# Normalisation moved between the tiles of the next stage, a rebuilt last layer, and a 64 by 50 histogram in a graph kernel

## The chip, the cores and the metric

The kernel runs on one core of a Trainium2 chip. A core has a matrix engine (PE, also TensorE), a vector engine (DVE), a scalar engine (ACT), a general engine (POOL), a queue engine that issues transfers (SP), and 16 DMA engines. Each engine works off its own list of instructions in order; they meet at semaphores. The metric is the device time of one execution in microseconds (us); lower is better.

## The reference

Four graph layers run over 3125 nodes with 128 features and 53125 edges sorted by target. Behind each layer stands a layer normalisation:

```python
def _layernorm(x, axis=-1, eps=1e-05):
    m = jnp.mean(x, axis=axis, keepdims=True)
    v = jnp.var(x, axis=axis, keepdims=True)
    return (x - m) / jnp.sqrt(v + eps)
...
    x = _layernorm(x + _L0_gnn_ref(x, src, dst), axis=-1)
    x = _layernorm(x + _L1_gnn_ref(x, edge_index), axis=-1)
    x = _layernorm(x + _L2_gnn_ref(x, edge_index, edge_type_4, ...), axis=-1)
    x = _layernorm(x + _L3_gnn_ref(x, edge_attr_128, edge_index, ...), axis=-1)
```

The first layer averages over neighbours and needs the number of edges of every node (`deg`). The second is a hyperbolic scan over the edges. The third is an attention over four edge types: it multiplies x with four matrices and gathers rows of these products. The fourth sums edge attributes per node and puts them, beside x, through two dense layers: `relu([x, agg] @ W1 + b1) @ W2 + b2`.

## The kernel before

The nodes lie in 25 tiles of 128 (`NTILE`), and five tiles make a group (`G` = 5, `NGRP` = 5). `X`, `RES`, `O` and `ATT` hold 25 x 128 f32 values in each of the 128 partitions. The program is a row of stages. Each stage is a block in which every engine has its own list, and at its end all engines meet at a barrier; what a stage saves is therefore not taken up by the next. Inside a stage the code is written out by hand for each engine: the order in the text is the order on the engine, and a `wait_ge` holds up everything behind it on that engine. `Steps.link` issues a DVE instruction and lets the next DVE instruction wait for its end; `Steps.go` issues without that wait.

Four places matter here.

The histogram (lines 337 to 392) counts the edges of each node. The target's low seven bits and its tile number are turned into one-hot rows by DVE, 25 columns of edges at a time (`hlo`, 25 x 128, and `hhi`, 25 x 25, lines 360 and 364), and PE multiplies them, 25 products a round, into `count_ps`. There are 17 rounds (`NCHUNK`), with two buffers. Beside it ACT and POOL split x into three bf16 parts.

The stage behind the scan (lines 1647 to 1734) works out the hyperbolic sum on DVE and then calls `normalise` (lines 602 to 613) for five groups, one after the other: sum, mean, subtraction, square, sum, variance, square root on ACT (`roots`, line 617), reciprocal, product. All of it is on DVE but for the root.

The table stage (lines 1849 to 1924) turns each tile on PE (line 1877), keeps the turned tile with ACT (line 1892), multiplies it with the matrices of the four types (lines 1881 to 1883), and DVE takes the products out of PSUM into one of two buffers `tstage`: three types in one copy of 444 columns (line 1906), the fourth (1908), the type marks (1909), the other half of the scores (1910); then it makes x + x W0 + bias (1911, 1913). POOL sends the buffer to DRAM by an indirect transfer (line 1920). Tile t waits for the transfer of tile t-2 (`stored`).

The end: after the attention comes a stage that is skipped with these inputs (lines 2353 to 2432, work beyond the first 64 units), then a stage of its own for the normalisation of RES and its copy to X (lines 2434 to 2454), then the last layer (lines 2457 to 2551). That one loads its weights at its start. PE turns X and ATT (2486, 2487), ACT keeps them (2515), PE multiplies (2491, 2492), ACT does the ReLU (2523), PE multiplies again (2499), and DVE adds the bias and the product to RES (2534, 2536); after every five tiles DVE normalises the group with `normalise`, and POOL sends the five tiles to the output (2548).

## Time and profile before

| | |
|---|---|
| Times of three runs | 2584.97, 2589.70, 2592.51 us, median 2589.7 |
| Profiled execution, its own time | 2588.68 us |
| Span of the profile | 2586.8 us, so 1.9 us lie outside the span |
| DVE busy | 1680.6 us (65%) |
| POOL busy | 1305.4 us (50%) |
| PE busy | 871.2 us (34%) |
| ACT busy | 632.7 us (24%) |

The shares are averages over stages that are limited by different things, and none of them says what a stage is worth. Since all engines meet between the stages, the way to read this profile is by stretches of time: where a stage begins and ends, and which engine is never idle in it or what it waits for. In rows of the order of time the first number is the start in us from the span's start, the second the duration, and the bracket the idle time before with what ended it. PEld is a load of weights on PE. An engine's instructions overlap by some hundredths of a microsecond, so that the distance of two starts can be less than a duration.

### The profile page before, as it was taken

How to read it: one execution, taken by the hardware profiler on the slowest of the kernel's cores; microseconds unless marked ns; L12 is line 12 of the kernel's file. 1: busy time of each engine (PE TensorE's matmuls, PEld its weight loads, DVE VectorE, ACT ScalarE, POOL GpSimd, SP SyncE). 2: the span in 40 equal slices, each digit the busy share in tenths (PEclk: the TensorE clock that was granted, in tenths of full speed). 3: DMA queues.
4: the chain of work that ended last, by engine and by line, in shares of the span. 5: the costliest groups of instructions: out<-in, count | busy, mean ns of one | idle time of the engine just before them, and what ended most of it. 6: DMA issues, size and time to landing. Idle time of an engine off the chain costs nothing. (4 is left out here: it accounts for less than half of the span.)

```text
span 2586.8 us, 25928 instructions
## 1 busy us (share of the span) xinstructions
PE 871.2 (34%) x4761; PEld 519.6 (20%) x4761; DVE 1680.6 (65%) x5862; ACT 632.7 (24%) x2091; POOL 1305.4 (50%) x1361
## 2 busy tenths in 40 slices
PE   1258888989700110201113411500012422232225
PEld 0123333545400110101012310300011211111114
DVE  7879888455621665747558788644566666766565
ACT  1035555000001443435445421011111111101002
POOL 2001111653047777777777310377577476766603
PEclk9958888999955555555556655955566666666677
DMA  1011111636332242333356610343455557454710
GB/s 41 0 48 64 77 64 67 163 123 194 122 52 68 71 108 71 93 86 89 71 89 109 140 40 25 127 118 105 93 156 156 146 154 134 143 160 134 141 65 26
DMA packets 212896, 254.42 MB, mean 98 GB/s; under 512 B 86865, under 2 KB 172184, under 8 KB 212748
## 3 DMA queue, kind: packets, MB, share of 16 engines
q0 software_dynamic: 45808, 85.38, 16.9%
q1 hardware_dynamic: 141372, 128.19, 16.8%
q10 hardware_dynamic: 25568, 39.33, 4.1%
q14 instruction: 110, 0.90, 0.1%
q8 instruction: 38, 0.62, 0.1%
HBM read 180.81 MB, written 72.01 MB: 98 GB/s over the span
## 5 line engine op out<-in xcount | busy, mean ns | idle before, releaser
L1440 POOL DMA_INDIRECT rank_rows<-m_tab,half_slots x492 | 534.7, 1087 | 231.8 <-issue 178.2
L1285 POOL DMA_INDIRECT pair<-t_tab,slot x492 | 511.0, 1039 | 233.7 <-issue 144.8
L1307 PE MATMUL acc<-wrow,ident 128*128 128x512 f32 x192 | 142.0, 832 | 626.2 <-DVEq L2286 626.2
L746 PE MATMUL sum_ps<-split,adj 128*128 128x384 bf16 x1875 | 342.8, 348 | 29.5 <-DVEq L757 17.1
L1454 PE MATMUL acc<-attr_rows,hot 128*32 128x128 f32 x1000 | 134.8, 379 | 626.5 <-ACT hot L1463 624.1
L1522 DVE TENSOR_TENSOR dot_prod<-rank_rows,X 128x640 f32<-128x640 f32 (+1 forms) x108 | 76.4, 762 | 260.9 <-DMA rank_rows<-m_tab,half_slots 240.6
L1454 PEld LDWEIGHTS acc<-attr_rows,hot 128*32 128x32 f32 x1000 | 110.6, 154 | 650.5 <-ACT hot L1463 630.6
L1476 ACT ACTIVATE dot_prod<-dot_prod 128x128 f32<-128x128 f32 x492 | 144.3, 294 | 380.9 <-DVE dot_prod L1522 380.9
L746 PEld LDWEIGHTS sum_ps<-split,adj 128*128 128x128 bf16 x1875 | 195.0, 104 | 174.3 <-issue 66.6
L1010 DVE TENSOR_SCALAR key_hot<-iota_k,edge_col 128x275 bf16<-128x275 f16 x600 | 182.9, 305 | 0.0
L1485 ACT ACTIVATE O<-O,ab 128x128 f32<-128x128 f32 x492 | 147.5, 387 | 117.7 <-DVEq L1605 117.7
L1307 PEld LDWEIGHTS acc<-wrow,ident 128*128 128x128 f32 x192 | 41.0, 265 | 630.8 <-DVEq L2286 630.8
L1008 DVE TENSOR_SCALAR lo_hot<-iota_k,edge_col 128x128 bf16<-128x128 f16 x600 | 149.2, 249 | 28.0 <-PE win_ps L901 25.1
L765 POOL CAST split<-X 128x128 bf16<-128x128 f32 x50 | 18.3, 366 | 293.5 <-DVEq L758 292.6
L2221 DVE COPY small<-pair 128x40 f32<-128x40 f32 (+1 forms) x54 | 10.4, 192 | 225.1 <-DMA pair<-t_tab,slot 218.8
L901 PE MATMUL win_ps<-key_hot,lo_hot 128*128 128x275 bf16 x600 | 127.1, 316 | 56.4 <-DVE key_hot L1010 53.9
L1624 DVE SCALAR_TENSOR_TENSOR O<-rank_rows,bab,O 128x128 f32<-128x128 f32 x492 | 141.1, 347 | 6.2 <-ACT O L1485 4.4
L754 DVE SCALAR_TENSOR_TENSOR X<-sum_ps,rdeg,X 128x128 f32<-128x128 f32 x225 | 78.9, 351 | 86.8 <-PE sum_ps L746 80.7
L937 ACT ACTIVATE adj<-win_ps 128x550 bf16<-128x550 f32 x200 | 89.7, 504 | 146.1 <-PE win_ps L901 146.0
L2156 ACT ACTIVATE ex<-ex 128x240 f32<-128x240 f32 (+1 forms) x54 | 20.8, 385 | 366.5 <-DVEq L2252 366.5
L1476 ACT ACTIVATION_READ_ACCUMULATOR dot_prod<-dot_prod 128x1 f32 x492 | 91.7, 186 | 0.0
L1920 POOL DMA_INDIRECT t_tab<-tstage,node x25 | 24.3, 971 | 121.1 <-DVEq L1912 121.1
(379 smaller groups left out, 2184.6 us busy)
## 6 DMA issues: line engine op xcount, KB each, us to landing
adj<-adj_tab SPq DMA_DIRECT2D x42, 800.0 KB, 4.4
attr_rows<-in_edge_attr_dram SPq DMA_DIRECT2D x100, 320.0 KB, 3.7
kept_rows<-keep ACTq DMA_DIRECT2D x50, 640.0 KB
kept<-kept_rows SPq DMA_DIRECT2D x48, 640.0 KB, 4.4
adj_tab<-adj SPq DMA_DIRECT2D x25, 800.0 KB, 3.3
rank_rows<-m_tab,half_slots POOLq DMA_INDIRECT x492
pair<-t_tab,slot POOLq DMA_INDIRECT x492
kept_scores<-small ACTq DMA_DIRECT2D x50, 40.0 KB
```

The source lines that it names most:

```text
L746: mm = pe.matmul(out, lhs[:, h, :], split[:, h].rearrange("p a d -> p (a d)"), start=h == 0, stop=h == NTILE - 1)
L901: mm = pe.matmul(win_ps[:, q % 2, j, 0:KEYS], lo_hot[w % RING][:, c, :], key_hot[w % RING][:, c, 0:KEYS], start=c == 0, stop=c == 1)
L937: act.activation(adj[t % TILES][:, :, at:at + n * width].rearrange("p h (j d) -> p j h d", j=n), win_ps[:, q % 2, first:first + n, 0:KEYS] ...
L1008: dve.tensor_scalar(lo_hot[w % RING][:, c, :], iota_k[:, 0:P], low_of(j, c, q), None, ALU.is_equal).then_inc(hot, 1)
L1010: dve.tensor_scalar(key_hot[w % RING][:, c, 0:KEYS], iota_k[:], key_of(j, c, q), None, ALU.is_equal).then_inc(hot, 1)
L1285: pool.indirect_dma_start(rows[q][:, k, :], None, table, bass.IndirectOffsetOnAxis(ap=slot[q][:, k:k + 1], axis=0)).then_inc(rows_in[q], 16)
L1307: pe.matmul(acc[:, 0:4 * P].rearrange("p (k d) -> p k d", k=4), ident[:], rows[:, 0:4, 0:D], start=start, stop=False, skip_group_check=True)
L1440: pool.indirect_dma_start(rows[q][:, k, :], None, m_tab, bass.IndirectOffsetOnAxis(ap=slot[q // 2][:, k // G, at_k:at_k + 1], axis=0)).the ...
L1454: mm = pe.matmul(acc[m * BLK:(m + 1) * BLK, t // 4, t % 4, :], hot32[t % 2][:, m, c, :], attr_rows[:, m, c, :], start=c == 0, stop=c == CH ...
L1476: lambda k: act.activation(prod[:, k, :], prod[:, k, :], ACT.Copy, accum_out=sdd[q % 2][:, 1, k:k + 1]))
L1485: lambda k: act.activation(O[:, k, :], O[:, k, :], ACT.Copy, scale=ab[:, 0, k:k + 1]))
L1624: t = s.go(STT(out=O[:, k, :], in0=R[:, k, 0:D], scalar=bab[:, 0, k:k + 1], in1=O[:, k, :], op0=ALU.mult, op1=ALU.add))
```

## The change

The histogram splits the target number at six bits instead of seven: `hlo` has 25 x 64 values a round and `hhi` 25 x 50, and the products give 64 x 50 sums. A copy and two PE products with parts of the identity matrix bring them into the form 128 x 25.

`normalise` leaves the stage behind the scan. In the table stage it is cut into `centre` (mean and subtraction, on DVE), `square_sums` (five ACT squares with sums and the root with the small term as a bias) and `scale_to` (reciprocal and product, on DVE). Groups 0 and 1 are begun ahead of the first tile; of the other groups one piece is done behind each tile. PE waits for `ready` before it turns the first tile of a group. ACT takes the 444 columns out of PSUM; DVE reads x W0 from the buffer.

The stage of normalisation ahead of the last layer is gone. The last layer does both normalisations in the same three parts, two pieces behind each tile, with the bias added for five tiles at a time. The four loads of weights are issued by SP in the skipped stage.

```diff
-                hlo = [sb(f"hlo{i}", [125, HIST_COLS, P], BF16, c1) for i in range(2)]
-                hhi = [sb(f"hhi{i}", [125, HIST_COLS, NTILE], BF16, c1) for i in range(2)]
+                hlo = [sb(f"hlo{i}", [125, HIST_COLS, HALF], BF16, c1) for i in range(2)]
+                hhi = [sb(f"hhi{i}", [125, HIST_COLS, 2 * NTILE], BF16, c1) for i in range(2)]
...
-                        dve.tensor_copy(cnt[:], count_ps[:, 0:NTILE]).then_inc(degrees, 1)
+                        dve.tensor_copy(halved[:], count_ps[0:HALF, 0:2 * NTILE]).then_inc(kept_halves, 1)
+                        dve.wait_ge(joined_halves, 1)
+                        dve.tensor_copy(cnt[:], tile_ps[:, 0:NTILE]).then_inc(degrees, 1)
...
+                        pe.wait_ge(kept_halves, 1)
+                        for side in range(2):
+                            mm = pe.matmul(tile_ps[HALF * side:HALF * (side + 1), 0:NTILE], ident[0:HALF, 0:HALF],
+                                           halved[:, side:2 * NTILE:2], start=True, stop=True)
+                        mm.then_inc(joined_halves, 1)
...
+        def centre(s, dve, g, A, st, centred):
+            a = A[:, cols(g), :]
+            s.link(dve.tensor_reduce(st[:, g, 0, :], a, AX.X, ALU.add))
+            s.link(dve.tensor_scalar(st[:, g, 0, :], st[:, g, 0, :], 1.0 / D, None, ALU.mult))
+            yield
+            s.link(dve.tensor_tensor(a, a, wide(st[:, g, 0, :]), ALU.subtract))
+            dve.sem_inc(centred, 1)
+            yield
+        def square_sums(act, g, A, squared, st, small, centred, summed_up, std_out, turn):
+            act.wait_ge(centred, turn + 1)
+            for k in range(G):
+                a = act.activation(squared[:, k, :], A[:, g * G + k, :], ACT.Square, accum_out=st[:, g, 1, k:k + 1])
+            a.then_inc(summed_up, 1)
+            act.wait_ge(summed_up, turn + 1)
+            act.activation(st[:, g, 2, :], st[:, g, 1, :], ACT.Sqrt, scale=1.0 / D, bias=small[:, 0:1]).then_inc(std_out, 1)
+        def scale_to(s, dve, g, out, A, st, std_out, turn):
+            dve.wait_ge(std_out, turn + 1)
+            s.link(dve.reciprocal(st[:, g, 3, :], st[:, g, 2, :]))
+            s.link(dve.tensor_tensor(out[:, cols(g), :], A[:, cols(g), :], wide(st[:, g, 3, :]), ALU.mult))
+            yield
...
-                        for g in range(NGRP):
-                            normalise(s, dve, g, X, sq, st, std_in, std_out, g)
...
                         if t + 1 < NTILE:
+                            if (t + 1) % G == 0:
+                                pe.wait_ge(ready, (t + 1) // G + 1)
                             pe.transpose(turn_ps[:, 1 - b, 0:D], X[:, t + 1, :], ident[:]).then_inc(x_turned, 1)
...
+                    squares(0)
+                    squares(1)
+                    turned_kept(0)
+                    for t in range(NTILE):
+                        if t + 1 < NTILE:
+                            turned_kept(t + 1)
+                        act.wait_ge(multiplied, t + 1)
...
+                            act.wait_ge(stored[t % 2], 16 * (t // 2))
+                            act.wait_ge(first_read, t - 1)
+                        b = stage[t % 2]
+                        act.activation(b[:, 0:3, 0:D + HK], prod_ps[:, t % 2, 0:3 * (D + HK)].rearrange("p (t n) -> p t n", t=3),
+                                       ACT.Copy).then_inc(tabled, 1)
+                        if t % G == 2 and t // G + 2 < NGRP:
+                            squares(t // G + 2)
...
+                    def ahead(g):
+                        if g + 2 < NGRP:
+                            yield from centre(s, dve, g + 2, X, st, centred)
+                        if g + 1 < NGRP:
+                            yield from normed(g + 1)
...
+                        next(side, None)
...
+                    sp.dma_start(Wa[:], W1m.rearrange("(a i) o -> i a o", a=2)).then_inc(last_weights, 16)
...
+                        if k == 1 and g:
+                            squares(1, g - 1)
+                        if k == 3 and g + 2 < NGRP:
+                            squares(0, g + 2)
+                    squares(1, NGRP - 1)
...
+                    def beside(g):
+                        if g:
+                            yield from centre(s, dve, g - 1, RES, st[1], centred[1])
+                        if g + 1 < NGRP:
+                            yield from features(g + 1)
+                        if g + 2 < NGRP:
+                            yield from centre(s, dve, g + 2, RES, st[0], centred[0])
+                        if g:
+                            yield from last_norm(g - 1)
...
-                            s.link(dve.tensor_tensor(RES[:, t, :], X[:, t, :], b2[:], ALU.add))
                             dve.wait_ge(outed, t + 1)
                             s.link(dve.tensor_tensor(RES[:, t, :], RES[:, t, :], y_ps[:, t % 2, 0:D], ALU.add))
                             dve.sem_inc(taken, 1)
+                            next(side, None)
+                            next(side, None)
```

`features(g)` is `scale_to` from RES into X, the signal `ready`, and one addition of the bias for five tiles; `last_norm(g)` is `scale_to` within RES and the signal `normed`.

ACT before, from the hyperbolic tangent behind the scan (L1670) over the roots of the five groups (L617) to the end of the table stage, where it only keeps turned tiles (L1892); names like `free4` are semaphores by their numbers:

```order
L1670 ACT_TABLE_LOAD
L1670 ACTIVATE w_th<-w_z 128x25 [waits free3]
L617 ACT_TABLE_LOAD
L617 ACTIVATE st<-st 128x5 [waits free7] x5
L1657 UNCONDITIONAL_BRANCH
L1886 UNCONDITIONAL_BRANCH [waits barrier_Pool_Activation_PE_DVE_SP_release]
L1892 ACTIVATE xT<-turn_ps 128x128 [waits free4] x2
L1892 ACTIVATE xT<-turn_ps 128x128 [waits free8,free4] x23
```

In this list the load for the root (L617) stands right behind the tangent, long before the first root is asked for.

ACT in the table stage now, from its first instruction to the keeping of the third turned tile (L1928 keeps a turned tile, L1946 takes the 444 columns, L638 is a square with its sum, L641 the root):

```order
L638 ACTIVATE sq,st<-X 128x128 [waits free4]
L638 ACTIVATE sq,st<-X 128x128 x4
L641 ACT_TABLE_LOAD
L641 ACTIVATE st<-st,small_term 128x5 [waits free6]
L638 ACTIVATE sq,st<-X 128x128 [waits free4]
L638 ACTIVATE sq,st<-X 128x128 x4
L641 ACTIVATE st<-st,small_term 128x5 [waits free6]
L1928 ACTIVATE xT<-turn_ps 128x128 [waits free14] x2
L1946 ACTIVATE tstage<-prod_ps 128x3x148 [waits free22,free18]
L1928 ACTIVATE xT<-turn_ps 128x128 [waits free18,free14]
```

Ten squares, a load of a function table and two roots stand ahead of the first turned tile, and each copy of 444 columns stands behind the keeping of the next tile.

DVE in the last layer before, the end of a group (L2534 adds the bias, L2536 the product, the rest is `normalise`):

```order
L2534 TENSOR_TENSOR RES<-X,b 128x128 [waits free2]
L2536 TENSOR_TENSOR RES<-RES,y_ps 128x128 [waits free12,free2]
L605 TENSOR_REDUCE st<-RES 128x5 [waits free2]
L606 TENSOR_SCALAR st<-st 128x5 [waits free2]
L607 TENSOR_TENSOR RES<-RES,st 128x640 [waits free2]
L608 TENSOR_TENSOR sq<-RES 128x640 [waits free2]
L609 TENSOR_REDUCE st<-sq 128x5 [waits free2]
L610 TENSOR_SCALAR st<-st 128x5 [waits free2]
L612 RECIPROCAL st<-st 128x5 [waits free18]
L613 TENSOR_TENSOR RES<-RES,st 128x640 [waits free2]
```

DVE in the last layer now, from the first tile of group 1 to its third (L2635 adds the product, L628 to L631 are `centre`, L645 and L646 `scale_to`, L2609 adds the bias for five tiles):

```order
L2635 TENSOR_TENSOR RES<-RES,y_ps 128x128 [waits free1,free11] x4
L628 TENSOR_REDUCE st<-RES 128x5 [waits free1]
L629 TENSOR_SCALAR st<-st 128x5 [waits free1]
L631 TENSOR_TENSOR RES<-RES,st 128x640 [waits free1]
L2635 TENSOR_TENSOR RES<-RES,y_ps 128x128 [waits free1,free11]
L645 RECIPROCAL st<-st 128x5 [waits free1,free27]
L646 TENSOR_TENSOR X<-RES,st 128x640 [waits free1]
L2609 TENSOR_TENSOR RES<-X,b 128x640 [waits free1]
L2635 TENSOR_TENSOR RES<-RES,y_ps 128x128 [waits free11,free1]
```

The first row is the last three tiles of group 0 and the first of group 1. Squares, their sums and the variance have left DVE; `centre` of group 0 and `scale_to` of group 2 now stand between the products of group 1, where before the products stood close together and the normalisation behind them.

## Rows read from the trace of the kernel before

**Rows 1.** The histogram in order of time (start, duration, engine, line, operation).

```profile
40.04 3.48 DVE L360 TENSOR_TENSOR hlo<-iol,dlof 125x3200 bf16<-125x3200 bf16 x1
40.18 0.84 PE L383 MATMUL count_ps<-hhi,hlo 125*128 125x25 bf16 x25 [15.36 <-DVE hhi L364]
43.44 0.80 DVE L364 TENSOR_TENSOR hhi<-iol,dhif 125x625 bf16<-125x625 bf16 x1
...
103.38 0.60 PE L419 MATMUL pre_ps<-cnt,high 128*128 128x25 f32 x2 [0.54 <-PEq L339]
```

**Rows 2.** The normalisation behind the scan in order of time, first and last group.

```profile
1582.66 0.82 DVE L605 TENSOR_REDUCE st<-X 128x5 f32<-128x640 f32 x1
...
1583.72 0.83 DVE L607 TENSOR_TENSOR X<-X,st 128x640 f32<-128x640 f32 x1
...
1586.74 0.19 DVE L612 RECIPROCAL st<-st 128x5 f32<-128x5 f32 x1 [0.27 <-ACT st L617]
...
1607.60 0.82 DVE L613 TENSOR_TENSOR X<-X,st 128x640 f32<-128x640 f32 x1
```

**Rows 3.** The table stage in order of time: its start, one tile, the last tile.

```profile
1610.37 1.21 DVE L1899 MEMSET tstage<- 128x608 f32 x2 [1.94 <-issue]
...
1610.90 1.84 PE L1881 MATMUL prod_ps<-Wj,xT 128*128 128x444 f32 x2 [0.15 <-ACT xT L1892]
...
1613.70 0.62 DVE L1906 COPY tstage<-prod_ps 128x444 f32<-128x444 f32 x1 [2.13 <-PE prod_ps L1883]
...
1627.86 0.62 DVE L1906 COPY tstage<-prod_ps 128x444 f32<-128x444 f32 x1 [1.10 <-DMA t_tab<-tstage,node]
...
1628.40 0.30 DVE L1908 COPY tstage<-prod_ps 128x148 f32<-128x148 f32 x1
...
1628.90 0.28 DVE L1911 TENSOR_TENSOR RES<-X,prod_ps 128x128 f32<-128x128 f32 x1
1629.33 0.29 DVE L1913 TENSOR_TENSOR RES<-RES,bias 128x128 f32<-128x128 f32 x1
...
1629.52 0.97 POOL L1920 DMA_INDIRECT t_tab<-tstage,node  x1 [1.89 <-DVEq L1912]
...
1632.50 0.62 DVE L1906 COPY tstage<-prod_ps 128x444 f32<-128x444 f32 x1 [1.09 <-DMA t_tab<-tstage,node]
...
1669.70 0.62 DVE L1906 COPY tstage<-prod_ps 128x444 f32<-128x444 f32 x1 [0.18 <-DMA t_tab<-tstage,node]
```

**Rows 4.** ACT in order of time: sums beside a copy, and a table load.

```profile
1308.91 0.29 ACT L1476 ACTIVATE dot_prod<-dot_prod 128x128 f32<-128x128 f32 x1
1309.11 0.19 ACT L1476 ACTIVATION_READ_ACCUMULATOR dot_prod<-dot_prod 128x1 f32 x1
1309.21 0.29 ACT L1476 ACTIVATE dot_prod<-dot_prod 128x128 f32<-128x128 f32 x1
...
1565.68 1.28 ACT L1670 ACT_TABLE_LOAD   x1
...
1566.98 0.23 ACT L1670 ACTIVATE w_th<-w_z 128x25 f32<-128x25 f32 x1
```

**Rows 5.** The last two stages in order of time.

```profile
2488.67 0.82 DVE L605 TENSOR_REDUCE st<-RES 128x5 f32<-128x640 f32 x1 [4.24 <-PEq L2353]
...
2519.17 0.43 SPq L2481 DMA_DIRECT2D b<-in_L_gnn_b_dram  x1
...
2523.20 0.74 ACT L2515 ACTIVATE inT<-in_ps 128x256 f32<-128x256 f32 x2 [7.73 <-PE in_ps L2487]
...
2526.45 0.29 DVE L2536 TENSOR_TENSOR RES<-RES,y_ps 128x128 f32<-128x128 f32 x1 [3.76 <-PE y_ps L2499]
...
2575.33 0.83 DVE L613 TENSOR_TENSOR RES<-RES,st 128x640 f32<-128x640 f32 x1
```

**Rows 6.** Stretches: length, PE, PEld, DVE, ACT, POOL busy (instructions), clock, DMA share, GB/s.

```profile
1613.70:1671.70 58.00, 37.91 (x167) 24.60 (x166) 40.27 (x150) 6.38 (x23) 23.65 (x25) 0.96 0.39 146
...
2535.00:2540.00 5.00, 4.96 (x30) 4.71 (x30) 3.26 (x10) 2.54 (x8) 2.86 (x3) 0.66 0.08 28
```

More of the change, by code:

```diff
@@ L28 @@
 HIST_COLS = 25
+HALF = 64
 BLK = 32
@@ L1899, in _, with normed @@
                         s.go(dve.memset(stage[i][:], 0.0))
+                    s.go(dve.memset(small[:], LN_EPS))
                     s.need(s.n)
+                    dve.sem_inc(blank, 1)
+                    def normed(g):
+                        yield from scale_to(s, dve, g, X, X, st, std_out, g)
+                        dve.sem_inc(ready, 1)
+                    def ahead(g):
[3 more added lines that the diff above has]
+                            yield from normed(g + 1)
+                    for g in range(2):
+                        for _ in centre(s, dve, g, X, st, centred):
+                            pass
+                    for _ in normed(0):
+                        pass
                     for t in range(NTILE):
+                        if t % G == 0:
+                            side = ahead(t // G)
                         b = stage[t % 2]
@@ L1910, in _ @@
                         s.go(dve.tensor_copy(XA[:, t, :], prod_ps[:, t % 2, 512 + D + HK:512 + D + HK + T * HK]))
-                        s.link(dve.tensor_tensor(RES[:, t, :], X[:, t, :], prod_ps[:, t % 2, 0:D], ALU.add))
+                        s.need(s.n)
                         dve.sem_inc(staged, 1)
+                        dve.wait_ge(tabled, t + 1)
+                        s.link(dve.tensor_tensor(RES[:, t, :], X[:, t, :], b[:, 0, 0:D], ALU.add))
+                        dve.sem_inc(first_read, 1)
                         s.link(dve.tensor_tensor(RES[:, t, :], RES[:, t, :], bias[:], ALU.add))
+                        next(side, None)
+                        if t % G == G - 1:
+                            for _ in side:
+                                pass
                 @block.gpsimd
@@ L2469, in build_program @@
             y_ps = psum("y_ps", [P, 2, 512], c1)
-            loaded, own, turned, kept, hidden, active, outed, taken, std_in, std_out, normed = (
-                sem(n, c1) for n in ("loaded", "own", "turned", "kept", "hidden", "active", "outed", "taken", "std_in",
-                                     "std_out", "normed"))
+            own, turned, kept, hidden, active, outed, taken, ready, normed = (
+                sem(n, c1) for n in ("own", "turned", "kept", "hidden", "active", "outed", "taken", "ready", "normed"))
+            centred, summed_up, std_out = ([sem(f"{n}{i}", c1) for i in range(2)] for n in ("centred", "summed_up", "std_out"))
             out_stored = gather_sem("out_stored")
@@ L2485, in turn @@
                     def turn(t):
+                        if t % G == 0:
+                            pe.wait_ge(ready, t // G + 1)
                         pe.transpose(in_ps[:, t % 2, 0:D], X[:, t, :], ident[:])
@@ L2530, in _, with features, last_norm @@
                     s = Steps(dve, own)
-                    dve.wait_ge(loaded, 64)
+                    s.link(dve.memset(small[:], LN_EPS))
+                    dve.wait_ge(last_weights, 64)
+                    def features(g):
+                        yield from scale_to(s, dve, g, X, RES, st[0], std_out[0], g)
+                        dve.sem_inc(ready, 1)
+                        s.link(dve.tensor_tensor(RES[:, cols(g), :], X[:, cols(g), :],
+                                                 b2[:].unsqueeze(1).to_broadcast([P, G, D]), ALU.add))
+                        yield
+                    def last_norm(g):
+                        yield from scale_to(s, dve, g, RES, RES, st[1], std_out[1], g)
+                        dve.sem_inc(normed, 1)
+                    def beside(g):
[7 more added lines that the diff above has]
+                            yield from last_norm(g - 1)
+                    for chain in (centre(s, dve, 0, RES, st[0], centred[0]), centre(s, dve, 1, RES, st[0], centred[0]),
+                                  features(0)):
+                        for _ in chain:
+                            pass
                     for g in range(NGRP):
+                        side = beside(g)
                         for t in range(g * G, g * G + G):
-                            s.link(dve.tensor_tensor(RES[:, t, :], X[:, t, :], b2[:], ALU.add))
                             dve.wait_ge(outed, t + 1)
@@ L2537, in _ @@
                             dve.sem_inc(taken, 1)
-                        normalise(s, dve, g, RES, sq, st, std_in, std_out, g)
-                        dve.sem_inc(normed, 1)
+                            next(side, None)
+                            next(side, None)
+                        for _ in side:
+                            pass
+                    for chain in (centre(s, dve, NGRP - 1, RES, st[1], centred[1]), last_norm(NGRP - 1)):
+                        for _ in chain:
+                            pass
                 @block.gpsimd
```

99 lines of the change are left out of this document (46 added, 53 removed).

## The prediction

> **What bounds the kernel now.** I read the page's table of 40 slices first: no engine is busy throughout, and the leader changes several times. So the shares say nothing of the change, and I went to the timeline of each stage that the change touches, then to the granted clock there. Every stage ends in a barrier, so what one saves comes off the whole.
>
> The histogram belongs to DVE: PE needs 0.84 us for the 25 products of a round and had idled for DVE's one-hot rows; DVE takes 3.48 for `hlo` and 0.80 for `hhi` [rows 1]. Behind the scan the five normalisations follow one another on DVE from 1582.66 to 1608.43, while every other engine but for the five roots has nothing to do [rows 2]. In the table stage neither DVE nor PE is the limit: DVE is busy 40 of 58 us [rows 6], and the copies at 1627.86 and 1632.50 had waited 1.1 us for a transfer. From the issue at 1629.52 to the copy that it released at 1632.50 are 2.98 us; with DVE's work on the tile ahead that is a ring of 4.64 us (1627.86 to 1632.50) over two buffers, 2.33 a tile [rows 3]. At the end, from 2488.67 to 2576.16, DVE normalises alone, waits for weights, and then alternates with PE [rows 5].
>
> **Prices.** A piece costs what stands between two starts. The sum with the mean takes 1.06 (1582.66 to 1583.72), the subtraction 0.83 and some 0.05 until the next: `centre` is 1.95. Reciprocal and product are 0.19 + 0.83 + 0.06: `scale_to` is 1.08 [rows 2]. A square with its sum is not in this trace, but a copy with its sum is, 0.30 from start to start; five, with the last read of 0.19 and a root of 0.2, give a set of 1.95. Its bounds are 1.9 and, if activation and read do not overlap (0.29 + 0.19), 2.9 [rows 4]. ACT's copy of 444 columns I put at 0.5: 256 columns take 0.37 [rows 5], 128 take 0.29 [rows 4], so 0.65 ns a column; DVE's 0.62 [rows 3] is the upper bound.
>
> **Histogram.** 3200 elements take 3.48 and 625 take 0.80, so 1.04 ns an element and 0.15 fixed [rows 1]. 1600 take 1.82 and 1250 take 1.45: 3.27 a round instead of 4.28. 17 rounds save 17.2 us. PE keeps its 25 products; even twice 0.84 lies within a round. Added at the end, with nothing beside it: one small copy (0.2) and two f32 products, priced by the pair of 0.60 that follows in the next stage [rows 1] at 0.6 each, with hand-offs 1.5 (1.0 to 2.0). Net -15.7.
>
> **Stage behind the scan.** Nothing replaces the five normalisations there: -25.8 [rows 2].
>
> **Table stage.** The opening gets longer. From 1610.37: two memsets and a small one to 1611.7, `centre` of group 0 to 1613.65, five squares to 1615.35, then a load of ACT's table of 1.28 [rows 4], which now stands between squares and root, and the root to 1616.85; `scale_to` to 1617.9. But ACT's list has the squares of group 1 ahead of the first turned tile, so that one is kept at 1618.95, and from there the first products take what they took, 2.80 (1610.90 to 1613.70) [rows 3]. The first tile starts at 1621.75 instead of 1613.70: +8.05.
>
> The price of the load rests on the row: the activation starts at 1566.98, 1.30 after the load began [rows 4]. The Trainium skill ("ScalarE: Activation LUTs", What ACT_TABLE_LOAD costs) puts a change of set at 2.66 us, since a drain of 1.38 comes with the load. By that rule both fused stages would open 1.4 us later and the estimate would be 2.8 us higher; no drain shows behind the load here, so the sum goes by the row.
>
> Per tile DVE now has three small operations of 0.65 together (the start of 1628.40 to that of 1628.90, and the end of the last), then two additions, 0.43 and 0.33: 1.41, beside ACT's copy [rows 3]. In groups 0 to 2 come 1.06, 0.88 and 1.08 for the three pieces: 10.1 for five tiles. The signal `ready` goes out behind the fourth tile, and PE, which must turn the next group's first tile ahead of the fifth tile's products, needs some 1.8 (1.5 busy a tile, 37.91 over 25 [rows 6], and hand-offs) until DVE has work again: +1.9, and +0.4 at the next tile. That makes 12.35 a group, 37.05 for three. ACT's squares behind the third tile lie beside DVE's pieces. In the last two groups the ring rules, shorter since copying is shared: 0.65 + 0.1 + 2.98, so 1.9 a tile, 9.5 for group 3 and 7.6 up to the last tile's start. 54.2 instead of the 56.0 from 1613.70 to 1669.70; and the last transfer goes out 0.9 earlier. The stage: +8.05 - 1.8 - 0.9 = +5.35. With the normalisation gone from the stage before: -20.4. If ACT's squares cover nothing of DVE's time, each of the three sets adds up to 2.
>
> **The end.** SP issues four loads in the skipped stage, 0.43 or a little more each [rows 5], ahead of its branch: the last stage starts up to 1.9 later, or 0 if the other engines read their bounds as long; I take 1.6. The wait for weights goes. The opening: `centre` twice (4.0), meanwhile squares, load and root to 5.1, `features` to 6.25, the second set of squares to 7.05, and then, as from 2523.20 to 2526.45 [rows 5], 3.25 to the first addition: 10.3.
>
> DVE's work in a middle group is five additions at 0.44 (0.29 and the link's wait, as in rows 3, 0.43), two `centre`, one `scale_to` with the bias addition 1.94, one `scale_to`: 9.1. Behind it stand ACT's two sets. The first cannot begin until DVE's `centre` at the group's first tile has ended (2.4 into the group), ends at 4.35, and then the third tile still needs keeping, ReLU and a product, 1.45: DVE, done at 4.8, waits 1.0. The second begins at 8.2, and DVE waits 2.0 ahead of the fifth tile and 0.5 behind it. So 12.55 each for groups 1 and 2. Groups 0, 3 and 4 have fewer pieces: 9.1, 8.2 and 8.05 in the same way. Together 50.5. The tail is `centre`, squares and `scale_to`: 5.0. From 2488.67 + 1.6 that is 10.3 + 50.5 + 5.0 later, 2556.0 against 2576.16 (the product from 2575.33) [rows 5]. The five output transfers behind it are the same. Net -20.2. If ACT ran freely, 12 us of waits less; if its sets take 2.9, ten more.
>
> **Sum.** -15.7 - 20.4 - 20.2 = -56.3. The profiled execution took 2588.7 us, 1.9 of it outside the span; 2532.4 becomes 2533 beside the median of 2589.7, which is 1.0 higher.
>
> **Rivals.** (a) PE falls to its lower clock in the fused stages. It was granted 0.96 of 2.4 GHz in the table stage, though it paused 1.3 us at every other tile, but 0.66 in 2535 to 2540, behind one of the last layer's normalisations [rows 6], 5.15 us of DVE each (25.8 over five, rows 2). At 1.2 GHz the first tile's 2.80 [rows 3] stands for each: 25 x 2.7 is 68, +14, and the PE part of eight waits in the last layer (some 1.1 each) doubles, +9: 2556. For it: pauses of 2 us at `ready`. Against it: they are shorter than those normalisations. The Trainium skill ("TensorE: Matmul & The Clock Gate", HAM oscillation) holds that bursts of products parted by long waits start at half clock each time; the row at 2535 agrees, that at 1613.70 does not.
>
> (b) ACT becomes the limit: a square costs 0.48, a set 2.9. Twelve sets lie on or near the path (two at each opening, seven in the last layer, one at the tail), 0.95 each: +11, 2544.
>
> (c) The buffers no longer overlap. ACT's copy waits for a transfer and a reader, and the keeping of the next turned tile stands behind it; if that held PE up, each tile would pay PE 1.8, the copies 0.65 and the transfer 2.98 in a row, 5.5: 25 x 5.5 is 137 instead of 54, +83, and the time 2616, slower than before. It decides from 4.5 us a tile on. Against it: ACT keeps tile t+1 ahead of the copy of tile t, so that PE is always a tile ahead.
>
> (d) The histogram saves nothing, because something other than elements sets `hlo`'s time, such as its 25 rows: 2549. Against it: 3.48 and 0.80 have the same 25 rows [rows 1].
>
> **How the numbers follow.** The forecast holds with 0.64, between 2520 and 2546; (a) 0.14, (b) 0.12, (c) 0.03, (d) 0.04, and 0.03 for waits that give everything back. What the waits in the last layer and the openings leave unknown is about 12 to either side; upward I go to (a). Range 2515 to 2557. All but (c) and half of the rest stay faster by more than 0.3% (8 us, about what can be told here): faster 0.94, within 0.02, slower 0.04.
>
> **What would show it.** `hlo` of 1.8 and `hhi` of 1.45, the histogram ending 16 us earlier. Behind the scan, no reduction before the barrier. In the table stage a first copy 11 us after the stage's start; groups of about 12.4 and then 9.5; once a group an idle DVE that PE releases. In the last layer waits for `y_ps` twice a group, and some 66 us from its first reduction to its last product. A first tile at 9 us or a set of squares of 2.9 would refute single terms; a tile pace over 3 us in the table stage, or a clock near 0.5, would make the forecast wrong.

## The result and the profile after

The changed kernel takes 2549.3 us (median of 2545.05 to 2551.78) beside 2591.1 for the kernel before on the same chip; the ratio is 0.984, with a 95% interval of 0.983 to 0.985. It is faster by some 42 us. The forecast was 2533, faster by 56: the sign holds, and the time is 16 us above the forecast. It lies inside the range of 2515 to 2557, but 3 us above the band of 2520 to 2546 in which the forecast was said to hold. The span of the profiled execution is 2548.8 (its own time 2550.52), 38.0 below the span before.

Since every stage ends in a barrier, the difference of the spans can be laid out by stretches, from the starts of instructions in both timelines:

| Stretch | Before | After | Change | Forecast |
|---|---|---|---|---|
| start to the end of the histogram | 103.38 | 87.55 | -15.8 | -15.7 |
| five normalisations behind the scan, and the way into the table stage | 27.7 | 1.6 | -26.2 | -25.8 |
| table stage: start to first tile | 3.33 | 11.29 | +8.0 | +8.05 |
| table stage: first tile to last | 56.0 | 62.25 | +6.25 | -1.8 |
| last tile to the next stage | 7.40 | 7.08 | -0.3 | -0.9 |
| attention's end to the first reduction of the end | 4.24 | 7.81 | +3.6 | +1.6 |
| that reduction to the last product | 87.49 | 71.33 | -16.2 | -21.8 |
| stretches that no edit touches | | | +2.7 | 0 |

The last row is mostly the long stretch from the histogram to the end of the sum behind the scan, 1479.25 before and 1481.96 after. In the traces shown below the same code takes 1479 to 1485 there, so these 2.7 us are within its spread. The rest of the missing time lies in three rows: the table stage's tiles (8.05), the last layer (5.6) and the way into it (2.0).

The histogram's last round after the change, in order of time (start, duration, engine, line, operation):

```profile
81.50 1.82 DVE L364 TENSOR_TENSOR hlo<-iol,dlof 125x1600 bf16<-125x1600 bf16 x1
83.24 1.46 DVE L368 TENSOR_TENSOR hhi<-iol,dhif 125x1250 bf16<-125x1250 bf16 x1
84.75 1.53 PE L389 MATMUL count_ps<-hhi,hlo 125*64 125x50 bf16 x25 [1.57 <-DVE hhi L368]
86.57 0.42 PE L406 MATMUL tile_ps<-halved,ident 64*64 64x25 f32 x4 [0.29 <-DVE halved L381]
87.55 3.49 DVE L450 TENSOR_TENSOR diag<-ident,cnt 128x3200 f32<-128x3200 f32 x1 [0.33 <-PEq L343]
```

These answer [rows 1]: 1.82 and 1.46 where 1.82 and 1.45 were worked out, and PE, at 1.53 for its 25 products instead of 0.84, still waits for DVE.

The table stage after the change: its first instruction, the load of ACT's table with the root behind it, the first tile, and then the first turned tile of the second group with what follows:

```profile
1571.09 1.21 DVE L1956 MEMSET tstage<- 128x608 f32 x2 [1.58 <-issue]
...
1576.04 1.28 ACT L641 ACT_TABLE_LOAD   x1
...
1577.34 0.30 ACT L641 ACTIVATE st<-st,small_term 128x5 f32<-128x5 f32 x1
...
1582.38 0.31 DVE L1983 COPY tstage<-prod_ps 128x148 f32<-128x148 f32 x1 [3.67 <-PE prod_ps L1919]
...
1591.69 0.47 PE L1912 MATMUL turn_ps<-ident,X 128*128 128x128 f32 x1 [4.56 <-DVEq L1963]
1591.96 1.69 PE L1917 MATMUL prod_ps<-Wj,xT 128*128 128x444 f32 x2
...
1594.49 1.59 PE L1917 MATMUL prod_ps<-Wj,xT 128*128 128x444 f32 x2
...
1594.52 0.31 DVE L1983 COPY tstage<-prod_ps 128x148 f32<-128x148 f32 x1 [2.94 <-PE prod_ps L1919]
```

L1963 is the signal `ready`. DVE waits 2.94 where the forecast had 1.9. PE's pause ahead of it is longer than DVE's wait, 4.56, because PE had been a tile ahead; and the products of 444 columns behind it take 1.69 and 1.59, while they take 0.91 to 0.98 away from such pauses and from the stage's start. The granted clock (column PEclk, behind the busy times) over all tiles and behind that pause:

```profile
1582.40:1644.60 62.20, 39.03 (x167) 26.14 (x165) 37.84 (x137) 22.43 (x81) 24.40 (x24) 0.83 0.30 117
1591.60:1597.00 5.40, 5.31 (x17) 3.57 (x18) 1.57 (x8) 1.44 (x5) 1.43 (x2) 0.61 0.14 58
```

Over the tiles it is 0.83, against 0.96 in [rows 6]. The same picture stands at 1605.6 (0.64) and 1619.7 (0.67). Groups take 14.23, 13.95, 13.89 and 11.51, and the last four intervals 8.67; the forecast had 12.35 three times, 9.5 and 7.6.

The end of the stage, where the ring of two buffers rules (a buffer is filled, POOL issues its transfer, and the next filling waits for the transfer to end):

```profile
1640.30 0.31 DVE L1983 COPY tstage<-prod_ps 128x148 f32<-128x148 f32 x1 [1.36 <-DMA t_tab<-tstage,node]
...
1641.54 1.07 POOL L2003 DMA_INDIRECT t_tab<-tstage,node  x1 [1.99 <-DVEq L1987]
...
1644.63 0.31 DVE L1983 COPY tstage<-prod_ps 128x148 f32<-128x148 f32 x1 [1.35 <-DMA t_tab<-tstage,node]
```

Two tiles take 4.33. From issue to the copy it releases are 3.09, close to the 2.98 of before; but the issue comes 1.24 after the tile's first copy, not 0.75.

The way into the last stage, and the beginning of that stage:

```profile
2461.09 0.40 SPq L2445 DMA_DIRECT2D Wa<-in_L_gnn_W_dram  x1
2461.54 1.40 SPq L2446 DMA_DIRECT2D Wb<-in_L_gnn_W_dram  x1
2463.00 0.42 SPq L2447 DMA_DIRECT2D b<-in_L_gnn_b_dram  x1
2463.47 0.65 SPq L2448 DMA_DIRECT2D b<-in_L_gnn_b_dram  x1
2465.57 0.06 DVE L2603 MEMSET small_term<- 128x1 f32 x1 [6.60 <-PEq L2441]
2466.78 0.82 DVE L628 TENSOR_REDUCE st<-RES 128x5 f32<-128x640 f32 x1 [1.15 <-DMA b<-in_L_gnn_b_dram]
```

The barrier opens 6.60 behind DVE's last work instead of 4.24. SP's four issues now stand ahead of it and take 3.0 together, one of them 1.40. Behind the barrier DVE still waits 1.15 for the last load.

The last layer: the set of ACT's squares behind the fourth tile of group 0 and what follows it into group 1, and the clock from the first addition of a product to the last:

```profile
2482.03 0.31 ACT L638 ACTIVATE sq<-RES 128x128 f32<-128x128 f32 x1 [3.08 <-DVEq L632]
...
2484.25 0.80 PE L2555 MATMUL h_ps<-inT,Wa 128*128 128x128 f32 x2 [3.47 <-ACT inT L2579]
...
2485.94 0.29 DVE L2635 TENSOR_TENSOR RES<-RES,y_ps 128x128 f32<-128x128 f32 x1 [3.13 <-PE y_ps L2563]
...
2487.65 0.29 DVE L2635 TENSOR_TENSOR RES<-RES,y_ps 128x128 f32<-128x128 f32 x1 [1.42 <-PE y_ps L2563]
```

```profile
2477.10:2532.70 55.60, 34.06 (x184) 30.73 (x182) 31.37 (x65) 27.70 (x123) 16.65 (x16) 0.71 0.05 18
```

This is the chain that the forecast described, with other sizes: ACT stands in its list waiting for DVE's subtraction, the turned tile behind the squares is kept late, PE pauses 3.47, restarts at half clock (0.80 instead of 0.49), and DVE waits, 20.9 us in 15 waits over the layer. In brackets the forecast: the opening, from the first reduction to the first addition of a product, is 10.33 (10.3), the stretch of the additions 55.6 (50.5), the tail behind them 5.4 (5.0).

### The profile page after: what moved, and what is told of

Read it like the earlier page. It is cut to its first block and busy times, and to the rows that moved or that the text cites. A ratio compares the mean times of both kernels' runs of the same rounds, so it can differ in the third digit from the quotient of the medians.

```text
span 2548.8 us, 26097 instructions
## 1 busy us (share of the span) xinstructions
PE 888.3 (35%) x4765; PEld 536.3 (21%) x4765; DVE 1619.4 (64%) x5770; ACT 667.4 (26%) x2266; POOL 1309.5 (51%) x1361
## 5 line engine op out<-in xcount | busy, mean ns | idle before, releaser
L2366 DVE TENSOR_TENSOR wrow<-kept,wgt 128x1280 f32<-128x1280 f32 (+1 forms) x54 | 74.1, 1371 | 14.7 <-DVE wrow L2366 10.0
```

## The experiments

Two readings fit these rows. One: the sum had the work right, and what is missing is PE's half clock behind its pauses, a part of rival (a). The other: the waits themselves were undercounted, by late signals and by the order of ACT's list, and the clock only goes with them. To judge single stages by their traces one needs the spread of unchanged code: in the other traces of this section that leave it as it is, the table stage's tiles take 62.0 to 64.2, the additions of the last layer 54.3 to 56.7, the way into it 7.6 to 8.9.

**PE kept busy in the table stage.**

```diff
                             if (t + 1) % G == 0:
+                                if t + 1 <= 3 * G:
+                                    for _ in range(4):
+                                        pe.matmul(spare_ps[:, 0:444], ident[:], wj[:, 0:CUT], start=True, stop=True)
                                 pe.wait_ge(ready, (t + 1) // G + 1)
```

> The changed kernel with four products more on PE (444 columns into spare PSUM, read by nobody) ahead of each of the three waits for `ready` inside the table stage. They fill 3.9 of PE's 4.6 us of pause and change nothing else. Theory (PE comes out of a pause at its half clock, and that is a part of each stall): the granted clock behind the wait goes from 0.61-0.67 to 0.95 or more, the product of 444 columns from 1.69 and 1.59 to 0.98, DVE's wait from 2.94 to about 2.0; each group is 1 to 1.9 us shorter, the stage 3 to 5.5 us. Rival (the clock there does not hang on PE's pause, or the stall is a matter of hand-offs): the durations and DVE's wait stay within 0.2, and the stage within 1 us or longer by the added products.

The first turned tile of the second group, and the clock behind it:

```profile
1593.77 0.33 PE L1916 MATMUL turn_ps<-ident,X 128*128 128x128 f32 x1 [1.53 <-DVEq L1967]
1593.94 0.92 PE L1921 MATMUL prod_ps<-Wj,xT 128*128 128x444 f32 x2
...
1595.33 0.31 DVE L1987 COPY tstage<-prod_ps 128x148 f32<-128x148 f32 x1 [1.67 <-PE prod_ps L1923]
```

```profile
1594.00:1597.00 3.00, 3.00 (x17) 2.09 (x17) 1.35 (x6) 1.37 (x4) 0.46 (x2) 1.00 0.26 104
```

Work that nobody reads makes the stage shorter: the clock is 1.00, the product takes 0.92 instead of 1.69, and DVE's wait is 1.67 instead of 2.94, three times alike. PE's pause is 1.53 instead of 4.56. The three groups take 12.35, 12.62 and 12.90, together 37.9 instead of 42.1, where the forecast had 37.05. The fourth group gives 1.7 back (13.18 instead of 11.51, with a wait of 1.95 for a transfer), and the tiles take 59.7. The whole time, at a ratio of 0.981 [0.979, 0.984] to the kernel before, cannot be told from the changed kernel's; the stage's own rows can.

**The signal one piece earlier.**

```diff
-                        yield from scale_to(s, dve, g, X, X, st, std_out, g)
-                        dve.sem_inc(ready, 1)
+                        for _ in scale_to(s, dve, g, X, X, st, std_out, g):
+                            dve.sem_inc(ready, 1)
+                            yield
```

> The changed kernel with one edit in the table stage: the signal `ready` goes out right behind the product of `scale_to` (behind the group's third tile) instead of one piece later (behind the fourth). Theory (the signal comes late, and DVE pays for it three times): the signal comes about 1.5 us earlier (end of the product 1590.1, signal 1591.6 in the changed kernel), PE's pause ahead of a group's first turned tile falls from 4.6 to about 3, DVE's wait for that tile's products from 2.94 to about 1.4 or less, and three groups of 14 us become 11.5 to 12.7: 4 to 7.5 us less in the stage. Rival (DVE's own pieces or the ring of transfers stand right behind that wait): groups stay at 13.5 or more, at most 1.5 us less in all.

The second turn of groups in that trace:

```profile
1605.59 0.48 PE L1912 MATMUL turn_ps<-ident,X 128*128 128x128 f32 x1 [3.05 <-DVEq L1963]
...
1605.85 1.69 PE L1917 MATMUL prod_ps<-Wj,xT 128*128 128x444 f32 x2
...
1608.48 0.31 DVE L1984 COPY tstage<-prod_ps 128x148 f32<-128x148 f32 x1 [1.31 <-PE prod_ps L1919]
```

PE's pause falls to 3.05 and DVE's wait to 1.31, as forecast, but the clock behind is still the lower one, and the next tile waits 1.06 more. Groups take 12.36, 13.21 and 13.22, two of them above the expected 11.5 to 12.7; the tiles take 3.6 us less (58.6), just under the expected 4 to 7.5. So the lateness and the clock are each a part of the stall: with the clock alone mended DVE waits 1.67, with the signal alone mended 1.31 and 1.06.

**One semaphore for POOL.**

```diff
                         s.need(s.n)
-                        dve.sem_inc(staged, 1)
                         dve.wait_ge(tabled, t + 1)
+                        dve.sem_inc(staged, 1)
...
                         pool.wait_ge(staged, t + 1)
-                        pool.wait_ge(tabled, t + 1)
```

PE's own wait for `tabled` goes with it, since `staged` now speaks for both.

> The changed kernel with one edit in the table stage: DVE signals `staged` only after it has itself seen ACT's `tabled`, and POOL and PE wait for `staged` alone instead of for two semaphores. Theory (POOL's second wait makes its issue late: 0.50 us between DVE's signal and the issue, where the kernel before had 0.2): the issue comes 0.2 to 0.3 earlier, the ring of two tiles takes 4.0 instead of 4.34, and the 62.25 us from the first tile to the last become 60.5 to 61.5. Rival (the 0.5 us is the queue's own time and has nothing to do with the second wait): the ring stays at 4.3 and the stage within 0.5 us.

Two tiles of the ring at its end:

```profile
1638.77 0.31 DVE L1982 COPY tstage<-prod_ps 128x148 f32<-128x148 f32 x1 [0.91 <-DMA t_tab<-tstage,node]
...
1639.72 0.97 POOL L2001 DMA_INDIRECT t_tab<-tstage,node  x1 [1.44 <-DVEq L1987]
...
1642.71 0.31 DVE L1982 COPY tstage<-prod_ps 128x148 f32<-128x148 f32 x1 [0.91 <-DMA t_tab<-tstage,node]
```

The issue comes 0.95 behind the tile's first copy instead of 1.24, and takes 0.97 instead of 1.07; the ring is 3.94 instead of 4.33, and the last four intervals take 7.88 instead of 8.67. So POOL's wait for two signals is what makes the issue late. It does so only where ACT's signal is the late one: where ACT's copy had ended early, the issue stood 0.93 behind the first copy in the changed kernel too (1587.51 to 1588.44). Over all tiles nothing is gained (62.7), since the 0.8 at the end is within the spread, and the first groups wait for PE, not for the ring. The expectation for the ring held, that for the stage did not.

**PE kept busy in the last layer,** with ACT's order as it is:

```diff
                     def first(t):
+                        if t in (5, 8, 10, 13, 15, 18):
+                            for _ in range(3):
+                                pe.matmul(spare_ps[:, 0:384], ident[:], ATT[:, 0:3, :], start=True, stop=True)
                         pe.wait_ge(kept, t + 1)
```

> The changed kernel with three products more on PE (384 columns of ATT into spare PSUM, read by nobody, some 2.5 us) in each of six pauses of the last layer, where PE waits for ACT's turned tile behind a set of squares (pauses of 2.5 to 3.5). ACT's order stays as it is. Theory (the half clock behind the pauses is what the last layer's middle groups cost over the 12.55 that were forecast; they took 13.7): the products behind the pauses take 0.49/0.39 instead of 0.80/0.64, DVE's waits of 2.37 and 1.42 fall to about 1.6 and 0.3, the 55.6 us from the first to the last addition of a product become 50 to 52. Rival (the waits come from ACT's order alone, and PE's clock adds nothing to the path): they stay at 54.5 or more.

A set of squares later the first h product, the two additions behind it, and the clock over all additions:

```profile
2493.30 0.49 PE L2559 MATMUL h_ps<-inT,Wa 128*128 128x128 f32 x2 [1.71 <-ACT inT L2583]
...
2494.28 0.29 DVE L2639 TENSOR_TENSOR RES<-RES,y_ps 128x128 f32<-128x128 f32 x1 [1.65 <-PE y_ps L2567]
...
2495.16 0.29 DVE L2639 TENSOR_TENSOR RES<-RES,y_ps 128x128 f32<-128x128 f32 x1 [0.60 <-PE y_ps L2567]
```

```profile
2474.00:2523.30 49.30, 35.33 (x219) 27.34 (x217) 31.00 (x65) 27.66 (x123) 16.70 (x16) 0.98 0.06 21
```

At a clock of 0.98 the stretch takes 49.3 where the forecast had 50.5 and the changed kernel takes 55.6; its middle groups take 12.18 and 12.19 (forecast 12.55, changed kernel 13.72 and 13.71). PE still waits 1.5 to 1.7 us for ACT behind the added products, so they are not in its way. In this stage the lower clock alone is enough to account for the missing time.

**ACT's squares one tile later.**

```diff
-                        if k == 1 and g:
+                        if k == 2 and g:
                             squares(1, g - 1)
-                        if k == 3 and g + 2 < NGRP:
+                        if k == 4 and g + 2 < NGRP:
                             squares(0, g + 2)
```

> The changed kernel with one edit in the last layer: ACT's two sets of squares stand one tile later in ACT's list (behind the third and the fifth tile of a group instead of the second and the fourth), so that the subtraction they wait for is done when ACT comes to them. Theory (ACT waits 2.4 to 3.1 us in its list for DVE's `centre`, with the keeping of turned tiles and the ReLU behind it, and so PE and then DVE stand still): ACT's waits ahead of the sets go from some 20 us in all to under 5, DVE's waits for y_ps from 20.9 to under 13, PE's pauses of 2.5 to 3.5 to under 2, and the stage is 6 to 10 us shorter. Rival (the sets are only moved, and `scale_to` then waits for the roots): DVE's waits for the roots (ahead of its reciprocals) take up most of it, the stage is at most 3 us shorter.

The waits over the last layer, summed by waiting and releasing line (us in all, count, longest), first of the changed kernel, then of this one, over the same 56 us:

```profile
DVE RES L2635 <- PE y_ps L2563: 20.9, 15, 3.1
ACT sq L638 <- DVEq L632: 17.8, 7, 3.1
```

```profile
ACT sq L638 <- DVEq L632: 12.5, 8, 3.5
DVE RES L2635 <- PE y_ps L2563: 9.0, 8, 3.4
```

Its busy times and clock from the first addition to the last:

```profile
2479.30:2523.10 43.80, 27.77 (x184) 24.68 (x182) 31.18 (x65) 27.82 (x122) 16.95 (x16) 0.89 0.06 22
```

DVE's waits more than halve, the stretch falls from 55.6 to 43.8, the stage from 71.3 to 59.9: 11.4 us for two numbers in the code, more than expected. The second list takes in the tail, with a wait of 3.5 that ACT has there; up to the last addition ACT waits 9.0. That is half of before, and less of a fall than expected (under 5). PE's waits for turned tiles fall from 21.0 to 7.1. DVE's wait for the roots is one of 1.6 in that stretch in both kernels, so the rival falls. The clock rose with the shorter waits, from 0.71 to 0.89. Of the 11.8 us, those between 49.3 and 43.8 are the order's: this kernel is 5.5 shorter than the one with busy PE, at a lower clock.

**The loads of weights in the last stage:** the four lines of SP move to the last stage's start, and PE, ACT and DVE wait for them at the first use.

```diff
-                    pe.wait_ge(last_weights, 64)
                     turn(0)
                     for t in range(NTILE):
                         if t + 1 < NTILE:
                             turn(t + 1)
+                        if t == 0:
+                            pe.wait_ge(last_weights, 64)
                         first(t)
```

> The changed kernel with the four loads of weights issued by SP at the start of the last stage instead of in the skipped stage ahead of it, and the waits for them moved to the first use (PE ahead of its first h product, ACT ahead of its first ReLU, DVE ahead of its first bias addition). Theory (SP's issues, 2.9 us with one of 1.40 among them, hold up the barrier of the skipped stage): the stretch from the attention's last addition to the first reduction of the last stage falls from 7.81 to 4.2-4.5, the opening stays at 10.3, the time is 3 to 3.6 us less. Rival (the loads land after the first use, or the stretch is that long for another reason): the stretch stays above 6, or the opening grows by 1.5 us or more; at most 1.5 us less.

The beginning of the last stage in that trace, in order of time:

```profile
2466.68 0.82 DVE L628 TENSOR_REDUCE st<-RES 128x5 f32<-128x640 f32 x1
2467.44 0.41 SPq L2540 DMA_DIRECT2D Wa<-in_L_gnn_W_dram  x1
...
2468.87 0.43 SPq L2543 DMA_DIRECT2D b<-in_L_gnn_b_dram  x1
```

The first reduction now stands ahead of the loads, 4.64 behind the attention's end instead of 7.81 (expected 4.2 to 4.5), and the opening is 10.62, within the 10.3 to 10.7 of the unchanged ones. All four issues together take 1.86 here.

As whole programs these single edits stand, beside the kernel before, at 0.981 (early signal), 0.983 (one semaphore), 0.982 (PE busy in the last layer), 0.980 (later squares) and 0.981 (later loads). Only the later squares, with an interval of 0.977 to 0.982, lie clear of the changed kernel's 0.983 to 0.985; the others touch it or nearly do, and their stages' rows have to speak for them.

**One part undone at a time.** The kernels take back the histogram, the normalisation behind the scan with the table stage, and the end.

> The changed kernel with the histogram of before (128 by 25), all else as changed. By the two traces the histogram's part is worth 15.8 us (its end at 87.55 instead of 103.38), so this runs 15.8 above the changed kernel, 25 below the kernel before, and the histogram ends at 103.4. Rival (an earlier end of the histogram is given back where the scan begins, so that the part is worth less than its stage shows): 10 or less above the changed kernel.

> The changed kernel with the normalisation behind the scan and the table stage of before. By the traces the part is worth 12.3 us (25.8 + 0.4 saved behind the scan, 8.0 + 6.25 added in the table stage, 0.3 saved at its end), so this runs about 12 above the changed kernel, 29 below the one before. By the sum of the prediction it would be 20.4 above and 21 below. Rival (the stages depend on one another, by the clock that one leaves to the next): neither, and the stretches of the unchanged stages differ by 2 us or more.

> The changed kernel with the stage of normalisation, the loads of weights and the last layer of before. By the traces the part is worth 12.6 us (16.2 saved in the last layer, 3.6 added ahead of it), so this runs about 12.6 above the changed kernel, 28 below the one before, with 4.24 us ahead of the first reduction. By the sum of the prediction it would be 20.2 above. Rival (the 3.6 us ahead of the last stage have another cause than the loads of weights): the stretch stays at 7 to 8 us here too.

Their ratios to the kernel before are 0.989 [0.988, 0.991], 0.989 [0.987, 0.990] and 0.989 [0.987, 0.991]. Beside the changed kernel's 0.984 the parts are worth 0.53, 0.45 and 0.48% of 2597.5, that is 13.8, 11.7 and 12.5 us, each to about 5. This agrees with what the traces gave the parts (15.8, 12.3, 12.6) and not with the forecast 20.4 and 20.2 of the second and third. Undone, the histogram ends at 103.38 again, and with the end undone the way into the last stage is 4.32, as it was 4.64 with the loads alone moved: the loads were its cost.

**All together.** The first kernel joins five edits: the early signal, three added products at each `ready`, one semaphore, the later squares and the later loads. The second adds five products on PE ahead of the first turned tile, in the table stage (shown) and, of 384 columns, in the last layer:

```diff
                         if t == 0:
+                            for _ in range(5):
+                                pe.matmul(spare_ps[:, 0:444], ident[:], wj[:, 0:CUT], start=True, stop=True)
                             pe.wait_ge(ready, 1)
```

> Five edits of the changed kernel together: `ready` right behind its product, three products more on PE ahead of each of three waits for `ready`, one semaphore instead of two for POOL, ACT's squares of the last layer one tile later, and the loads of weights in the last stage. If the gains add up, since they lie in different waits: the table stage from first to last tile 52 to 54 instead of 62.25 (then DVE's own 10.8 a group), the stretch ahead of the last stage 4.6 instead of 7.8, the last layer 60 instead of 71.3; the time about 24 us under the changed kernel, near 2525. Rival (in the table stage the ring of transfers takes over, as it did behind the added products alone): the table stage stays above 57, the time at 2530 or more.

> The five edits of best1, and five products more on PE at the start of the table stage and of the last layer, ahead of the first turned tile. Theory (PE comes out of the stage's start at its half clock as well: 444 columns in 1.85, h in 0.79 and 0.64): the table stage's opening is 10.1 instead of 11.3, the last layer's 9.7 instead of 10.3 to 10.7, together 1.6 to 2 us less than best1. Rival (the added products are still running when the first tile could be turned, or the clock rises no sooner): the openings stay within 0.3 or grow.

They take 2527.1 (ratio 0.976 [0.975, 0.978]) and 2524.3 (0.975 [0.973, 0.976]), both clearly under the changed kernel. In the first the table stage's tiles take 54.3, the forecast's 54.2 by another way, and the stage's normalisation no longer keeps DVE waiting for PE; the way into the last stage is 5.2, the last layer 60.6, each a little over what was expected (52 to 54, 4.6 and 60). In the second the table stage opens in 10.04 and the last layer in 9.17 (11.30 and 10.62 in the first). The first product and the first tile of its table stage:

```profile
1581.44 1.01 PE L1922 MATMUL prod_ps<-Wj,xT 128*128 128x444 f32 x2 [0.38 <-ACT xT L1933]
...
1582.93 0.31 DVE L1989 COPY tstage<-prod_ps 128x148 f32<-128x148 f32 x1 [2.41 <-PE prod_ps L1924]
```

The first product takes 1.01 where it took 1.85, and DVE waits 2.41 where it waited 3.67. Whether the second is faster than the first as a whole, their intervals don't tell.

## Why the prediction was right or wrong

- Histogram: right, -15.8 for -15.7, by 1.04 ns an element and a fixed part; rival (d) falls.
- Normalisation behind the scan: right, -26.2 for -25.8.
- Opening of the table stage: right, +8.0 for +8.05. The load of ACT's table is as short as in [rows 4]: its root starts 1.30 behind its beginning. The Trainium skill ("ScalarE: Activation LUTs", What ACT_TABLE_LOAD costs) would have 2.66 there with a drain. This trace does not agree.
- ACT's set of squares: right, and rival (b) falls: five squares stand 0.29 to 0.30 apart, and a set takes 1.90 from its first square to the end of its root (2482.03 to 2483.93).
- The waits for `ready`: wrong in size, 2.94 for 1.9. The step that failed is the 1.8 that PE was said to need "until DVE has work again": it took PE's pace from a stage in which PE stood 1.5 at most and was granted 0.96. At full clock the step holds (1.67). What it missed is in the paragraph on rival (a): the argument against the lower clock compared DVE's wait of 2 with the earlier pauses of 1.3 and 5.15; but PE's pause is not DVE's wait. In the changed kernel PE had a tile of lead, so it stood 4.56 while DVE stood 2.94. PE's own pause was to be read in the kernel before as well: ahead of the row at 2535 PE had stood 3.82, not 5.15 (its product at 2534.81), and the clock was 1.00 up to 2536.0 and 0.50 from 2536.5. So that row agrees with a burst that starts at half clock less well than the prediction says. The three groups cost 5.0 more than forecast, and 4.2 of it went with added products alone.
- The ring: missed, 2.17 a tile for 1.9. The term "0.65 + 0.1" from copy to issue was 1.24; the wait of POOL for two signals explains 0.3 of it. With the 3.1 us of the last two groups this makes up the rest of the table stage's 8.05.
- Rival (c) did not happen: 2.6 us a tile, far from 4.5.
- SP's loads: missed, +3.6 for +1.6. One issue took 1.40, not "0.43 or a little more", and that the wait for weights goes was wrong by 1.15.
- The last layer: the mechanism was right, ACT's list was named as the cause and its waits were placed where they are; the size was off by 5.6. In the middle groups the first set's wait was 0.76 for 1.0; the terms that were too small are DVE's waits at the second set, 2.37 and 1.42 for 2.0 and 0.5, where PE's products run at half clock. With PE kept at 0.98 they are 1.65 and 0.60, and the whole stretch is 1.2 below the forecast, so the lower clock accounts for all of it. It is not the only remedy: with the later squares PE's pauses shrink, and the stretch is shorter still.
- So the time lies between the forecast and rival (a) at 2556, whose price was for half clock throughout: the granted clock was 0.83 in the table stage and 0.71 in the last layer, not 0.5. Rival (a) happened in part, and the time is inside the range because the range was drawn up to it. Behind pauses of 4.56 and 3.47 the products at 1591.96 and 2484.25 took 1.69 and 0.80, where 0.92 and 0.49 stand in the runs with added products. The Trainium skill ("TensorE: Matmul & The Clock Gate", HAM oscillation) says that bursts of products parted by long waits start at half clock each time. These two rows agree; the product at 2492.28, behind a pause of 2.54, does not (clock 1.00 there, 0.50 from 2493.6).

What stays open: why the same issue of a load takes 1.40 in the skipped stage (1.16 to 1.54 in the other traces that have it there) and 0.46 in the last one; and whether the part of the squares' gain that lies in the clock (0.71 to 0.89) follows wholly from the shorter waits, since no run separated it.

## What to carry to other kernels

When work of another engine is put into PE's list of waits, price the pause of PE itself, from its last product to its next, not the wait of the engine behind it, and read the granted clock behind pauses of that length. In a list that runs in order, put an instruction that waits for another engine where that engine will have finished, and give a signal in the same piece as the work it speaks of. A stage that other engines skip still costs what its queue issues: here 3.2 us, back when the loads moved.

## What the runs showed of the hardware

- Products that nobody reads shortened two stages, by 2.6 and 6.3 us, because PE then came out of its pauses at full clock (1.00 granted behind the pauses of the table stage instead of 0.61, 0.98 over the additions of the last layer instead of 0.71).
- The clock can fall after PE has started again: behind a pause of 2.54 in the last layer the first h product took 0.49 at a clock of 1.00, and the products 1.2 us later took 0.57 and 0.64 (clock 0.50 from 2493.6); in the run with the early signal a product of 444 columns took 1.02 behind a pause of 2.98 and 1.69 at the next tile.
- Waiting for two semaphores ahead of POOL's indirect transfer cost 0.3 us at the tiles where the second signal came late (1.24 instead of 0.95 behind the tile's first copy), and there the issue itself took up to 1.09 instead of 0.97. Where the second signal had come early, the issue stood 0.93 behind the copy and took 0.97.
